# DLRM tower: the last layer with layer 2's values stationary, and results stored from 128 partitions

### What is the reference?

```python
e = jnp.stack([tbl_0[ids[:, 0]], ..., tbl_25[ids[:, 25]]], axis=1)
combined = jnp.concatenate([dense_features[:, None, :], e], axis=1)
interactions = jnp.einsum('bnd,bmd->bnm', combined, combined)
z = jnp.concatenate([dense_features, interactions[:, _TRIU_I, _TRIU_J]], axis=1)
h = jnp.concatenate([z, dense_features], axis=1)
h = jnp.maximum(h @ W_top1 + b_top1, 0.0)   # 607 -> 512
h = jnp.maximum(h @ W_top2 + b_top2, 0.0)   # 512 -> 256
y = h @ W_top3                              # 256 -> 1
```

### What does the change do?

The operands of the last layer change places. For each chunk c and each tile t of 128 samples, `h2[:, c, t*128:(t+1)*128]` is the stationary side and the one column of `w3` moves, so that the result of tile t stands in column t of 128 partitions. `y` has 128 partitions with 2 numbers each instead of 1 partition with 256, ScalarE copies that shape, and the store writes it to the same 256 places of `out`, each number by itself.

```diff
@@ -209,7 +209,7 @@
         packT = sb("packT", [128, PAIR_CHUNKS, PB])
         h1 = sb("h1", [128, N1, PB])
         h2 = sb("h2", [128, N2, PB])
-        y = sb("y", [1, PB])
+        y = sb("y", [TB, TILES])
         spare = sb("spare", [1, 1])
         ident = sb("ident", [128, 128])
         first = sb("first", [D, early.shape[1]])
@@ -329,7 +329,8 @@
             sp.dma_start(rest, late[:, :]).then_inc(weights_in, 16)
 
             sp.wait_ge(layer_read, len(LAYER_STEPS))
-            sp.dma_start(out.rearrange("b n -> n b"), y[:]).then_inc(stored, 16)
+            sp.dma_start(out.rearrange("(t b) n -> b (t n)", t=TILES), y[:],
+                         allow_slow_non_contiguous=True).then_inc(stored, 16)
             sp.wait_ge(stored, 16)
 
         @block.gpsimd
@@ -496,8 +497,10 @@
                     for c in range(N2):
 
                         pe.wait_ge(layer_read, LAYER["n", N1 + c])
-                        last = pe.matmul(pS[0:1, BANK_OF["n", k], 0:PB], w3_sb[:, c:c + 1], h2[:, c, :],
-                                         start=(c == 0), stop=(c == N2 - 1))
+                        for t in range(TILES):
+                            last = pe.matmul(pS[:, BANK_OF["n", k], t:t + 1], h2[:, c, t * TB:(t + 1) * TB],
+                                             w3_sb[:, c:c + 1], start=(c == t == 0), stop=(c == N2 - 1),
+                                             skip_group_check=True)
                 last.then_inc(layer_done, 1)
 
 
@@ -586,7 +589,7 @@
                     n = k - N1
                     last = act.activation(h2[:, n, :], bank[:, 0:PB], ACT.Relu, bias=b2_sb[:, n:n + 1])
                 else:
-                    last = copy(y[:], bank[0:1, 0:PB])
+                    last = copy(y[:], bank[:, 0:TILES])
                 last.then_inc(layer_read, 1)
 
             def pack_first(t):
```

### What did one profiled run look like?

One profiled execution on the slowest core, in us unless ns is written; L12 is line 12 of the kernel. 1 busy time (PEld: TensorE's weight loads), 2 busy tenths in 40 slices (PEclk: granted clock), 3 DMA queues, 4 the chain that ended last, 5 costly groups with the idle time before them and its releaser, 6 DMA issues.

```text
span 77.6 us, 1158 instructions; the slowest of 8 cores (74.4 to 77.6 us)
## 1 busy us (share of the span) xinstructions
PE 67.5 (87%) x415; PEld 59.5 (77%) x415; DVE 43.3 (56%) x134; ACT 39.3 (51%) x64; POOL 34.4 (44%) x38
## 2 busy tenths in 40 slices
PE   1982999999999199999699789998799997999990
PEld 1862878989999088988589689996799974888820
DVE  4379997938928999999300005543469976000000
ACT  2694345048508930994502305997657573234221
POOL 4468687747773797858686186700000000000000
PEclk9999999999999999999999999999999999999999
DMA  0969999999999999831121111210000000000000
GB/s 11 68 218 245 308 277 317 319 351 300 332 263 331 328 326 370 326 106 32 36 66 44 34 34 34 72 34 0 0 0 0 8 0 0 0 0 0 0 0 1
DMA packets 3005, 10.06 MB, mean 130 GB/s; under 512 B 844, under 2 KB 856, under 8 KB 2872
## 3 DMA queue, kind: packets, MB, share of 16 engines
q1 hardware_dynamic: 2018, 8.02, 33.2%
q0 software_dynamic: 960, 1.97, 9.8%
q10 hardware_dynamic: 22, 0.01, 0.0%
HBM read 9.99 MB, written 0.00 MB: 129 GB/s over the span
## 4 chain that ended last, share of the span: by engine, by line
PE 64%; DVE 19%; DMA 8%; ACT 3%; issue 2%; SPq 1%; DVEq 0%
PE pS L408 29%; PE pS L442 19%; DVE onehot L633 13%; DMA raw<-in_hot_tables 8%; PE pS L460 7%; DVE tab L642 5%; PE pS L468 4%; PE pS L418 3%; ACT embT L533 2%; PE pS L499 1%; ACT gram L533 1%; DVE inter L655 1%; DVE packed L310 1%; PE pS L481 1%; SPq L316 1%
## 5 line engine op out<-in xcount | busy, mean ns | idle before, releaser
L348 POOL DMA_INDIRECT emb<-in_tbl,idx x30 | 33.6, 1119 | 15.1 <-issue 7.6
L633 DVE TENSOR_SCALAR onehot<-chunk 128x256 fp32r<-128x256 f32 x92 | 20.8, 301 | 3.6 <-PE pS L408 1.7
L408 PE MATMUL pS<-onehot,raw 128*128 128x256 f32 x68 | 18.5, 433 | 4.1 <-DVE onehot L633 2.3
L533 ACT ACTIVATE embT<-pS 128x256 f32<-128x256 f32 (+2 forms) x19 | 14.3, 805 | 12.7 <-PE pS L408 9.6
L408 PEld LDWEIGHTS pS<-onehot,raw 128*128 128x128 f32 x68 | 14.6, 220 | 7.2 <-DVE onehot L633 2.8
L442 PE MATMUL pS<-embT 128*128 128x104 f32 x128 | 15.5, 276 | 1.7 <-ACT embT L533 1.7
L442 PEld LDWEIGHTS pS<-embT 128*128 128x128 f32 x128 | 14.8, 192 | 2.3 <-ACT embT L533 2.1
L299 DVE COPY gram<-pS 32x208 f32<-32x208 f32 x16 | 8.3, 519 | 14.0 <-PE pS L442 13.9
L408 PE MATMUL pS<-onehot,tab 128*128 128x256 f32 x116 | 16.0, 291 | 0.1
L408 PEld LDWEIGHTS pS<-onehot,tab 128*128 128x128 f32 x116 | 14.6, 191 | 0.7 <-DVE onehot L633 0.3
L533 ACT ACTIVATE tab<-raw 128x1024 fp32r<-128x1024 f32 (+1 forms) x7 | 7.7, 1093 | 10.7 <-DMA raw<-in_hot_tables 6.2
(11 more groups left out here) (31 smaller groups left out, 23.4 us busy)
## 6 DMA issues: line engine op xcount, KB each, us to landing
raw<-in_hot_tables SPq DMA_DIRECT2D x9, 512.0 KB
raw<-in_late SPq DMA_DIRECT2D x1, 1284.0 KB
raw<-in_hot_tables SPq DMA_DIRECT2D x2, 640.0 KB, 17.3
first<-in_early SPq DMA_DIRECT2D x1, 640.0 KB, 21.6
emb<-in_tbl,idx POOLq DMA_INDIRECT x30, 7.2
hot_rows<-in_hot_ids ACTq DMA_DIRECT2D x1, 11.0 KB
idx<-in_ids SPq DMA_DIRECT2D x1, 15.0 KB, 2.0
out_y<-y SPq DMA_DIRECT2D x1, 1.0 KB
```

The source lines that it names most:

```text
L348: pool.indirect_dma_start(out=emb[:, t * COLD[0] + k, :], out_offset=None, in_=tables[order[1 + k] - 1][:, :], in_offset=bass.IndirectOffs ...
L408: last = pe.matmul(pS[:, BANK_OF["h", n], 0:width], rows_of[:, c, :], cols[:, c, :], start=(part == c == 0), stop=(part == len(parts) - 1 ...
L533: return act.activation(dst, src, ACT.Copy)
L633: last = dve.tensor_scalar(cols[:, c, :], chunk[0:HR, n, hot_cols(n)], float(c), None, ALU.is_equal)
```

### How fast was the old version?

| | us |
|---|---|
| time, median of 3 runs | 79.38 (78.7 to 80.19) |
| profiled execution, its own time | 79.35 |
| its span on the slowest core (core 4) | 77.6 |
| spans of the 8 cores | 74.4 to 77.6 |
| TensorE busy in that span | 67.5 |
| ScalarE busy | 39.3 |
| VectorE busy | 43.3 |

### What was predicted before the run?

The prediction took the serial chain of last matmul, copy, store issue and landing wait to bound the end. Its terms, +0.03 - 0.15 + 1.3, about +1.2 us, took 79.38 to 80.6 us, range 79.6 to 82.2 us.

### Faster or slower?

The kernel now needs 17.1% more time.

The changed kernel takes 92.53 us (median of 4 runs, 92.18 to 93.27) against 79.29 us for the kernel before: a ratio of 1.171, 95% interval 1.160 to 1.182. It is 13.2 us slower. Some executions here fall into a slower state of the chip, and a ratio with an interval compares the other executions alone, so it can differ a little from the quotient of two medians. The profiled execution took 92.18 us, with a span of 90.4 us on the slowest core, core 1.

A forecast was written before the change was run, and what follows sets the result against it.

The forecast's parts named there:

- What bounds the end: Last microsecond and a half of the kernel: nothing overlaps, each step releases the next, so every change reaches the end in full.
- The matmuls: Last TensorE step: four one-column passes with their own weight loads take 0.64 us against 0.61 us, no gain.
- the copy: ScalarE's copy of y at the end: two columns per partition instead of 256 on one, about 0.15 us saved.
- the price of the store: Final store: 256 pieces of 4 bytes take 2.4 us to landing against 1.1 us, so 1.3 us are added.
- The way to a slower end that the prediction named: Final store: doubled per-piece cost for writes adds 3.6 us, ending near 82.8 us; chance of slower 0.35.

### Why was the prediction wrong?

**What bounds the end was read rightly.** The prediction said that at the end of the kernel each step releases the next, so that every change of these steps reaches the end in full. The wait for the store grew by 12.7 us, from 0.8 to 13.5 us, and the slowest core's span by 12.8 us.

**The matmuls and the copy came out as estimated.** Four passes of one column, each with its own weight load, were put at 0.64 us in place of 0.61 us, from the rate of the Gram product's weight loads; the step took 0.62 us. Of the 0.64 us, 0.54 us came from that rate and 0.1 us was added to drain; no run shows this 0.1 us by itself, so how closely the sum came is in part luck. A saving of 0.15 us was expected for the copy of 2 numbers on 128 partitions; it went from 0.37 to 0.17 us. A run with the exchanged operands and a store of 64 bytes from each partition, which landed in 1.4 us, took 0.9995 times the time of the kernel before (0.994 to 1.005). So the exchange costs nothing that these runs can measure.

**The step that failed is the price of the store, put at 1.3 us more than before, where the slowest core measured 12.8 us more.** The prediction took the nearest row, a load of 128 pieces of 120 bytes that landed in 2.0 us, and scaled it by the number of pieces: 256 pieces, 2.4 us to landing, where the row of 1 KB had taken 1.1 us. Measured were 7.3 to 15.7 us to landing on the eight cores, 13.9 us on the slowest. Two things were wrong with it. The row was a load, and it tells nothing of how long a store takes from its last packet to its landing. And the number of pieces, which carried the estimate, isn't what costs: with the same 256 pieces of 4 bytes laid 64 bytes apart, the store landed in 1.6 us on seven cores and 2.5 us on the eighth, and the kernel took 1.003 times the time before (0.997 to 1.008).

**The main cause is that the single numbers were stored side by side, so that 16 separate writes fall into each 64 bytes of one compact KB.** On the slowest core the records of the DMA engines show all packets of the store done 1.2 us after its issue began, and then 12.7 us without a packet until the store counts as landed. With half as many pieces over the same KB (8 bytes each) the landing fell to 2.7 to 5.7 us and the kernel to 83.17 us; with the same 256 pieces 64 bytes apart it fell to 1.6 to 2.5 us, and nothing was left of the loss. With 16 numbers still sharing each 64 bytes, but the groups 1 KB apart, the wait stayed at 3.6 to 8.0 us, where the pieces 64 bytes apart, over the same 16 KB, waited 1.2 to 2.1 us. So a store whose pieces share 64 bytes is slow also without the small extent.

**About half of the loss comes with a second core.** With one core running alone the changed kernel took 82.67 to 83.07 us in all four executions, with 7.5 us of waiting for the store; with two cores it took 90.7 to 91.6 us in three of four, one core landing in 8.2 us and the other in 15.3 us. So of the 12.7 us by which the wait grew on the core that sets the time (0.8 to 13.5 us), about 6.7 us come with its own writes and about 6.0 us with the other core. With all eight, one core of each neighbouring pair (0 and 1, 2 and 3, ...) landed in 7.3 to 8.2 and the other in 13.3 to 15.7 us, although each core writes an output of its own. The Trainium skill's page "HBM Reference", in its opening line, has the memory shared between pairs of NeuronCores; the pairs in these traces agree with that. In every pair of the changed kernel's profile, of the profile with half as many pieces and of the one with two cores, the long wait fell to the core that had issued its store later, counted from its own first instruction (76.12 against 73.80 us, for one). That is how it would look if one core's writes were served after the other's; as the records of two cores have no common start, it is not shown. With the groups spread 1 KB apart, and the store split in two transfers, this doubling was not seen.

**The way to a slower end that the prediction named had the right term but the wrong mechanism.** It charged twice the load's extra time for each 128 pieces, 3.6 us in all, and so 82.8 us. A price by count can't tell the 92.53 us of pieces side by side from the 79.97 us of pieces 64 bytes apart. Its 82.8 us lay outside the prediction's own range, which ended at 82.2 us, although the chance of over 2% slower stood at 0.35; every price in it came from that one load.

**The size of a piece doesn't decide it either.** Pieces of 4 bytes landed in up to 15.7 us side by side and in 1.6 to 2.5 us 64 bytes apart, and pieces of 64 bytes in 1.4 to 1.5 us. The Trainium skill says in "DMA: Bandwidth & Descriptors", section "Specifications", that DMA does a read-modify-write below 512 bytes; all of these pieces are below that, and those that had 64 bytes to themselves were cheap, so smallness alone is not what the runs charge for. A write that has to read first could explain why two of them in the same place wait for each other, but no record shows it at work.

**What stays open.** These runs don't tell whether the unit that is shared is 64 bytes or smaller; at 64 bytes apart the cost is gone. The groups of 64 bytes that stayed slow lay 1 KB apart, a spacing that no cheap store had; a store with a single number at each such place was not run, so a part of that spacing in the 3.6 to 8.0 us is not excluded. Nor do the runs show why a second core that writes an output of its own lengthens the wait in the compact form. Eight pieces in each 64 bytes cost much less than half of sixteen (landings of 2.7 to 5.7 against 7.3 to 15.7 us), so a fixed price for each write doesn't fit.

### What carries over to other kernels?

Before a result is turned so that it lies across partitions, look at what each partition then stores: single numbers whose neighbours come from other partitions made a 1 KB store take 13.9 us to land at the end of this kernel, where one row had taken 1.1 us. Give each partition 64 bytes of its own, or lay the numbers 64 bytes apart if the output's layout allows it, or keep the result as one row, which was as fast here as the exchanged layer with a cheap store. And don't price a store from a load of like shape: what counts is when the store lands, which shows in the wait for the store and not in the records of the DMA engines.

### What did the runs show of the hardware?

- A store's packets can be through the DMA engines in 0.3 us, and the store can still take 12.7 us more to count as landed: the DMA view shows idle engines all that time.
- 256 writes of 4 bytes landed in 1.6 us (2.5 us on one core of eight) when they lay 64 bytes apart, and in 7.3 to 15.7 us side by side.
- A second core that runs the same kernel can double the time to landing of a store of single numbers side by side, though it writes another output: 7.9 us with one core, 8.2 and 15.3 us with two.
- Writing more can be faster: 8 KB in pieces of 64 bytes landed in 1.4 to 1.5 us, 1 KB in pieces of 8 bytes in 2.7 to 5.7 us.
